# Low parts of units 5 to 7 moved from GpSimd to VectorE, and a new order of the low parts, the one-hots and the last heads' rows

### What does this kernel compute?

```python
def gnn(x, adj, W_seq, a1, a2, W_out, b_out):          # N = 2048, D = 512, H = 16 heads of 32
    seq = (x @ W_seq).reshape(N, H, DH)
    scores = einsum('nhd,d->hn', seq, a1)[:, :, None] + einsum('nhd,d->hn', seq, a2)[:, None, :]
    scores = leaky_relu(scores, 0.2) + (1.0 - adj)[None] * -65500.0
    hidden = einsum('hij,jhd->ihd', softmax(scores), seq).reshape(N, D)
    return elu(hidden @ W_out + b_out)
def ffn(x, Wg, W1, W2, W3):                            # E = 8 experts, hidden 1024, top 2
    top, idx = top_k(x @ Wg.T, 2)
    gating = sum(one_hot(idx, E) * softmax(top)[..., None], axis=-2)
    hidden = silu(x @ W1[e].T) * (x @ W2[e].T)         # for every expert e
    return sum over e of gating[:, e] * (hidden @ W3[e].T)
x = x + gnn(layernorm(x), adj, ...)
x = x + ffn(layernorm(x), ...)
```

### Which lines change?

The low parts of the up weights of units 6 and 7, and of the down weights of units 5 to 7, are made by VectorE; GpSimd keeps the down parts of units 0 to 4, and makes that of unit 4 before the power that the norm waits for. On VectorE the first two one-hots of the next group move from behind the first pair's product to behind the second pair's, and units 6 and 7 are split on either side of them. Units 0 and 1 are split in the last slot, ahead of that slot's sums, unit 2 right after the slots. ScalarE turns the last heads' rows into hidT (keep_hidT) before it splits unit 3.

```diff
--- before.py
+++ after.py
@@ -84,7 +84,7 @@
 PAIRS = UN // UPP
 PPE = UPE // UPP
 SPLIT_AT = {q - (3 if q < PAIRS // 3 else 2): (UPP * q, UPP * q + 1) for q in range(AHEAD // UPP, PAIRS)}
-ON_POOL = (6, 7)
+DN_POOL = 5
 UPR1, DNR1 = 4, 6
 OHT_RING = 3
 EPG = 2
@@ -338,7 +338,6 @@
         up_hi_ok = sem("up_hi_ok")
         dn_hi_ok = sem("dn_hi_ok")
         up_lo_ok = sem("up_lo_ok")
-        up_lo_pool = sem("up_lo_pool")
         dn_lo_ok = sem("dn_lo_ok")
         dn_lo_dve = sem("dn_lo_dve")
         up_done = sem("up_done")
@@ -446,18 +445,14 @@
 
         def up_there(eng, u):
 
-            by_pool = sum(v in ON_POOL for v in range(u + 1))
-            if u in ON_POOL:
-                eng.wait_ge(up_lo_pool, by_pool)
-            else:
-                eng.wait_ge(up_lo_ok, u + 1 - by_pool)
+            eng.wait_ge(up_lo_ok, u + 1)
 
         def down_there(eng, u):
 
-            if u < AHEAD:
+            if u < DN_POOL:
                 eng.wait_ge(dn_lo_ok, u + 1)
             else:
-                eng.wait_ge(dn_lo_dve, u + 1 - AHEAD)
+                eng.wait_ge(dn_lo_dve, u + 1 - DN_POOL)
 
         def turned_oh():
 
@@ -704,7 +699,7 @@
                 dve.wait_ge(up_hi_ok, u + 1)
                 uh, ul, dh, dl = places(u)
                 nc.vector.tensor_tensor(ul, raw_at(u)[:, 0:WUP], uh.bitcast(F32), ALU.subtract).then_inc(up_lo_ok, 1)
-                if u >= AHEAD:
+                if u >= DN_POOL:
                     dve.wait_ge(dn_hi_ok, u + 1)
                     nc.vector.tensor_tensor(dl, raw_at(u)[:, WUP:], dh.bitcast(F32), ALU.subtract).then_inc(dn_lo_dve, 1)
 
@@ -868,6 +863,8 @@
 
             def all_rows():
 
+                split_lo(6)
+                split_lo(7)
                 X_lows()
                 for u in range(UN):
                     hidden(u)
@@ -889,9 +886,13 @@
                         product(p)
                         if p >= 1:
                             hidden_low(p - 1)
-                        if i == 0 and e % EPG == 0 and e + EPG < E:
+                        if p == 0:
+                            split_lo(6)
+                        if i == 1 and e % EPG == 0 and e + EPG < E:
                             one_hot(e + EPG)
                             one_hot(e + EPG + 1)
+                        if p == 1:
+                            split_lo(7)
                         for u in SPLIT_AT.get(p, ()):
                             split_lo(u)
                     elif p == PAIRS:
@@ -946,6 +947,9 @@
             for n in range(SLOTS):
                 if n >= MIXED:
                     masks(n)
+                if n == SLOTS - 1:
+                    split_lo(0)
+                    split_lo(1)
                 if n in TAKE:
                     take_sums(TAKE[n])
                 if n in TAKE_AV:
@@ -960,8 +964,7 @@
                     uv_low(REST[n])
                 if n in MAKE:
                     uv_make(MAKE[n])
-            split_lo(0)
-            split_lo(1)
+            split_lo(2)
             for at in range(SLOTS, SLOTS + 8):
                 if at in TAKE_AV:
                     take_av(TAKE_AV[at])
@@ -970,7 +973,6 @@
                         combine(NG - 1, slice(0, HG - 1))
                     take_sums(TAKE[at])
             combine(NG - 1, slice(HG - 1, HG))
-            split_lo(2)
             split_lo(3)
             for k in range(RT):
                 x2(k)
@@ -1129,9 +1131,6 @@
             def split_lo(u):
 
                 uh, ul, dh, dl = places(u)
-                if u in ON_POOL:
-                    pool.wait_ge(up_hi_ok, u + 1)
-                    nc.gpsimd.tensor_tensor(ul, raw_at(u)[:, 0:WUP], uh.bitcast(F32), ALU.subtract).then_inc(up_lo_pool, 1)
                 pool.wait_ge(dn_hi_ok, u + 1)
                 nc.gpsimd.tensor_tensor(dl, raw_at(u)[:, WUP:], dh.bitcast(F32), ALU.subtract).then_inc(dn_lo_ok, 1)
 
@@ -1147,11 +1146,9 @@
                 nc.gpsimd.tensor_copy(unit_gates[:, t, 0:P], ident[:]).then_inc(unit_ok, 1)
             pool.wait_ge(x2_ok, 2 * RT - 1)
             split_lo(3)
+            split_lo(4)
             pool.wait_ge(var_ok, 1)
             nc.gpsimd.tensor_tensor(rs[:, 1, :], rs[:, 0, :], minus_half[:, 0:RT], ALU.pow).then_inc(rs_ok, 1)
-            pool.wait_ge(gate_dve, PLACED)
-            for u in range(4, AHEAD):
-                split_lo(u)
 
         @block.scalar
         def _(act):
@@ -1345,8 +1342,8 @@
             for u in range(3):
                 split_hi(u)
             keep_hidT(NG - 2)
+            keep_hidT(NG - 1)
             split_hi(3)
-            keep_hidT(NG - 1)
             for k in range(RT):
                 act.wait_ge(proj_ready, k + 1)
                 nc.scalar.activation(ez[:, k, :], bank[2 + k][:], ACT.Exp).then_inc(ez_ok, 1)
```

### What does the profiler show before the change?

The page is one execution under the profiler, slowest core; times in us unless marked ns, Lnnn a source line. Parts: engine busy times, 40 slices in busy tenths (PEclk is TensorE's granted clock), DMA queues, the critical chain, the costliest instruction groups (busy, mean ns, idle before and its releaser), DMA issues.

```text
span 348.6 us, 5946 instructions; the slowest of 8 cores (345.7 to 348.6 us)
## 1 busy us (share of the span) xinstructions
PE 326.5 (94%) x2034; PEld 265.2 (76%) x2034; DVE 296.5 (85%) x519; ACT 255.0 (73%) x488; POOL 127.6 (37%) x148
## 2 busy tenths in 40 slices
PE   6899799999999599999788799999999999999993
PEld 5567799998988488866456588888888888888882
DVE  2787799999999987749789999699899989999842
ACT  2594387869979999990774679497887879697820
POOL 2477077977868887781409300000000000000000
PEclk9999699999999999999999999999999999999999
DMA  5995810002110058304923999979999999999201
GB/s 146 334 316 68 55 38 2 0 18 18 15 32 15 18 181 240 125 0 153 305 85 129 316 327 355 324 240 302 324 325 343 281 331 326 330 324 319 84 0 68
DMA packets 18420, 62.86 MB, mean 180 GB/s; under 512 B 4289, under 2 KB 6353, under 8 KB 18130
## 3 DMA queue, kind: packets, MB, share of 16 engines
q1 hardware_dynamic: 16274, 61.91, 56.4%
q0 software_dynamic: 2112, 0.52, 2.9%
HBM read 63.46 MB, written 0.54 MB: 184 GB/s over the span
## 4 chain that ended last, share of the span: by engine, by line
PE 74%; DVE 10%; DMA 8%; issue 2%; POOL 2%; SPq 1%; ACT 1%; DVEq 0%
PE bank L1384 12%; PE bank L1385 12%; PE bank L1386 12%; PE bank L1440 9%; DMA xall<-x 7%; PE bank L1455 5%; PE bank L1416 5%; PE bank L1417 4%; PE bank L1418 4%; PE bank L1521 2%; DVE up_lo L706 2%; PE bank L1548 2%; DMA w_raw<-ffn_w 2%; DVE oh L816 2%; POOL mask L1115 1%
## 5 line engine op out<-in xcount | busy, mean ns | idle before, releaser
L706 DVE TENSOR_TENSOR up_lo<-w_raw,up_hi 128x1024 fp32r<-128x1024 f32 x62 | 79.0, 1277 | 4.3 <-ACT up_hi L1196 4.0
L1115 POOL TENSOR_SCALAR mask<-s_bc,s_big 128x256 uint8<-128x256 f32 x90 | 72.4, 804 | 17.1 <-PE bank L1440 9.1
L1180 ACT ACTIVATE mask<-s_bc,s_neg 128x256 fp8e5<-128x256 f32 x166 | 69.2, 496 | 5.3 <-PE bank L1440 4.8
L1196 ACT CAST up_hi<-w_raw 128x1024 fp32r<-128x1024 f32 x64 | 67.6, 1057 | 6.2 <-PE bank L1386 3.8
L1440 PE MATMUL bank<-uv,mask 128*128 128x198 bf16 x512 | 53.2, 247 | 3.5 <-DVE mask L651 1.9
L1440 PEld LDWEIGHTS bank<-uv,mask 128*128 128x128 fp8e5 x512 | 44.4, 97 | 14.1 <-DVE mask L651 2.8
L1384 PE MATMUL bank<-up_hi,Xe_hi 128*128 128x512 f32 x128 | 50.8, 397 | 0.6 <-DVE Xe_lo L823 0.6
L1386 PE MATMUL bank<-up_hi,Xe_lo 128*128 128x512 f32 x128 | 50.4, 394 | 0.0
L1385 PE MATMUL bank<-up_lo,Xe_hi 128*128 128x512 f32 x128 | 50.2, 392 | 0.0
L1197 ACT CAST dn_hi<-w_raw 128x512 fp32r<-128x512 f32 x64 | 40.0, 625 | 0.0
L651 DVE SCALAR_TENSOR_TENSOR mask<-mask,adj 128x256 int32<-128x256 int32 x64 | 32.0, 520 | 7.7 <-ACT mask L1180 5.5
(11 more groups left out here) (217 smaller groups left out, 639.5 us busy)
## 6 DMA issues: line engine op xcount, KB each, us to landing
w_raw<-ffn_w SPq DMA_DIRECT2D x64, 768.0 KB, 7.2
xall<-x SPq DMA_DIRECT2D x4, 512.0 KB, 9.2
xT_raw<-xT SPq DMA_DIRECT2D x2, 1024.0 KB, 15.1
xall<-x SPq DMA_DIRECT2D x2, 1024.0 KB, 21.2
s_bc<-s_rows SPq DMA_DIRECT2D x16, 128.0 KB, 4.1
w_seqT<-W_seqT SPq DMA_DIRECT2D x1, 1024.0 KB, 10.1
w_out<-W_out SPq DMA_DIRECT2D x1, 1024.0 KB
adj<-adjT POOLq DMA_DIRECT2D x4, 128.0 KB, 8.6
```

The source lines that it names most:

```text
L706: nc.vector.tensor_tensor(ul, raw_at(u)[:, 0:WUP], uh.bitcast(F32), ALU.subtract).then_inc(up_lo_ok, 1)
L1115: last = nc.gpsimd.tensor_scalar(mask[:, n % RING, k, :].bitcast(U8), s1_bc[:, h % S1_RING, :], BIG, s2_big[:, BJ * b + k, h:h + 1], ALU.m ...
L1180: last = nc.scalar.activation(mask[:, n % RING, k, :], s1_bc[:, h % S1_RING, :], ACT.Identity, scale=-1.0, bias=s2_neg[:, BJ * b + k, h:h ...
L1196: nc.scalar.copy(uh, raw_at(u)[:, 0:WUP]).then_inc(up_hi_ok, 1)
```

### How fast was the old version?

| | before |
|---|---|
| time, median of 3 runs | 349.89 us (349.69 to 351.35) |
| the profiled execution: its time, span | 350.47 us, 348.6 us |
| TensorE, VectorE, ScalarE, GpSimd busy | 94%, 85%, 73%, 37% of the span |
| up_lo on VectorE (128x1024), x62 | mean 1277 ns |
| dn_lo on VectorE (128x512), x56 | mean 683 ns |
| 184 to 198 us: TensorE, VectorE, GpSimd busy | 11.27, 14.00, 10.61 of 14.00 us |
| 198 to 238 us: TensorE, VectorE, GpSimd busy | 40.00, 36.54, 0.00 of 40.00 us |
| 198 to 238 us: share of the DMA engines, GB/s | 0.93, 313 |

### What happened to the run time?

The kernel now needs 1.1% less time.

The kernel after takes 346.58 us (345.78 to 347.58, 6 runs), the one before beside it 350.47 us (349.31 to 351.35, 6 runs). The ratio is 0.9887, with a 95% interval of 0.9864 to 0.991: 3.9 us less.

The account below looks back on a forecast made before the run. Two places were taken to set the end: ScalarE's order in the projection and the first expert's opening, with TensorE gapless from 198 us. 0.5 plus 2.73 less 0.7 is 2.5 us, from 349.89 to about 347.3 us, between 346.0 and 348.9.

Parts of the forecast that it names:

- the main cause: First expert's opening: GpSimd making low parts stretches VectorE's two up_lo and four one-hots; about 2.8 and 3.7 us would go.
- the 0.5 us ahead of the experts: Projection: hidT kept 1.25 us sooner, about 0.6 us reaching the norm; unit 4's early down part may take 0.2 back.
- The rival: Opening: stretching comes from ScalarE or loads, VectorE's 4.6 us become some 8, kernel about 353 us; slower given 0.06.
- The removal of both waits: First expert's opening: TensorE's waits of 0.40 and 2.33 us for the product and h_lo both go.
- The gain of the opening: First expert's opening: 2.73 us from TensorE's two waits, less 0.7 us of waiting back.
- The 0.7 us given back: After the one-hots: VectorE behind, units 7, 8 and 9 ahead of pair 2's product; 0.7 us of waiting back.

### Why was the prediction right, and where it missed?

The forecast was 347.3 us, 2.6 us less than the 349.89 us known then, within 346.0 to 348.9, and faster by over 0.5% with 0.72. Measured were 346.58 us, 3.9 us less than the kernel before beside it (350.47 us). The direction and the main cause were right. That the time came as near is in part luck: the opening of the first expert gave 1.1 us more than forecast, and the 0.5 us ahead of the experts never came.

**The main cause was named rightly.** While GpSimd made the low parts of units 5 to 7, VectorE needed 5.40 us for two up_lo that take 2.35 without it, and 4.83 us for one-hots that take 1.11. TensorE waited 0.40 and 2.33 us behind them. With the edits of the opening alone, and all ahead of the expert layer as before, the kernel took 347.84 us against 351.76 (ratio 0.9875), so they make the whole gain, as far as the intervals tell. With the low parts on VectorE but the one-hots in their old place it took 348.26 us (0.9891), and the one-hots took 1.11 us in that place: the cause is GpSimd's work, not the order. The rival, that the stretching came from ScalarE or the loads and would stretch what VectorE takes over, fell too: in the kernel after the one-hots took 1.11 us with ScalarE busy throughout and a DMA share of 1.03, where they had taken 4.83 at 1.01.

**The removal of both waits** was right to the full 2.7 us. The forecast put it down to both edits. Moving the low parts alone removes both waits; the new order alone, with GpSimd's load left in place, leaves the 0.4 us wait and about 0.5 us of the long one, and gained 0.57% (349.51 us against 351.76).

**The gain of the opening was sized too small**: forecast at 2.73 us less 0.7. It measures 3.8 us, 14.30 to 10.48 us on the mean of the cores. Two terms were missing. The first is about 0.4 us on every core: on core 6, which the forecast read and which kept the full clock, the stretch fell by 3.13 us (13.61 to 10.48) and not by the waits' 2.73. The waits are counted from the modelled end of a matmul (0.39 us), but without a wait the next one starts 0.23 us behind its start, so they delay TensorE by 0.56 and 2.49 us. The second is TensorE's clock, 0.7 us on the mean. On four of the eight cores the matmuls behind the wait started 0.43 us apart instead of 0.23, at a granted clock of 0.57 over 4 us, which cost 1.3 us more; on a fifth the clock fell 1.3 us later, and most of its loss lies behind the stretch. With matmuls put into the wait all eight ran at full clock behind it. As the time is that of the slowest core, this term weighs more than its mean: an estimate from these stretches, less the 0.5 us given back below, is 2.6 us for a core at full clock and 4.0 us for one of the four.

**The 0.7 us given back** by VectorE's being behind is about 0.4 us: the rest of the kernel takes 151.75 us instead of 151.37, or 0.5 us if the core whose clock fell late in the kernel before (152.31) is left out. One transposition of the next expert's hidden rows now waits for VectorE on every core, 0.12 to 0.14 us and on one core 0.50, where before none waited; the rest of it isn't traced.

**The 0.5 us in front of the experts was the step that failed.** The forecast took the 1.25 us by which ScalarE kept the last heads' rows late from the slowest core, and expected 0.6 of it, less 0.2, to reach the end (its sum has 0.5). In that execution the copy was on time on five of the eight cores, and its lateness 0.3 us on the mean. The edit does what it says: in both executions with it the copy follows within 0.05 us on all 16 cores, where it had come up to 1.5 us late on 16 of 40. But two things cost as much. The split of unit 3 stands between the copy and the exponential, which begins 1.73 us behind the copy on every core and not 1.58; the shortest this part takes on a core is now 19.72 us, not 19.52. And on cores 1 and 3 of the kernel after VectorE, with units 0 to 2 in front of it, came over 1 us late to the last sums. The timeline of core 3 of the kernel after:

```profile
152.50 4.89 POOL L1135 TENSOR_TENSOR dn_lo<-w_raw,dn_hi 128x512 fp32r<-128x512 f32 x3
...
152.52 1.53 DVE L646 SCALAR_TENSOR_TENSOR mask<-mask,adj 128x256 int32<-128x256 int32 x1 [0.92 <-POOL mask L1117]
...
153.98 4.49 DVE L701 TENSOR_TENSOR up_lo<-w_raw,up_hi 128x1024 fp32r<-128x1024 f32 x2
...
162.47 0.56 DVE L652 TENSOR_REDUCE sums<-bank 128x132 f32<-128x396 f32 x1
...
164.36 0.44 PE L1462 MATMUL bank<-ident,hid 128*128 128x128 f32 x2 [1.90 <-DVE hid L668]
```

Beside three down parts of GpSimd the last mask takes 1.53 us (0.43 on six cores) and the two up_lo 4.49. The last sums start at 162.47 though TensorE was done at 160.70, and it then waits 1.90 us. It is the interference of the opening once more, in front of the work that ends last. The 4.49 us alone don't do it: on core 7 the same two took 4.51 us, the mask 0.43, and TensorE waited 0.17 us, as on four others. In sum the part takes 20.22 us instead of 19.85, which is within what it varies by when it is unchanged (19.85 to 20.24 in five executions), so that neither a gain nor a loss is shown. With these edits alone the kernel did gain 0.64% (349.58 us against 351.94), but in the opening, 12.61 us instead of 14.30: they also take one down part off GpSimd there.

### What carries over to other kernels?

Where two engines' rows are longer while they overlap than when they run alone, read the cost from the overlap, not from the busy shares: to take 4.6 us of work over from GpSimd made VectorE sooner done (on core 6, done up to unit 7 at 10.0 us after the first up matmul, where before, without that work, it had made the one-hots and the second product only at 11.8 us). Several edits can cure the same wait, so their gains measured one by one (here 1.1% for the low parts, 0.6% for the order and 0.6% for the part ahead, against 1.1% in full) aren't to be added. And read a wait on all cores and in more than one execution: what a stretch costs behind it differed between cores by 1.3 us, and how late a step is by up to 1.5 us, while the slowest core of one execution was taken for all.

### What did the runs show of the hardware?

- A VectorE instruction that began beside a running subtraction of GpSimd ended only behind it: on core 6 of the kernel before, one-hots that take 0.34 us alone took 0.97, 2.46 and 1.30 us, each ending 0.08 us after GpSimd's. VectorE's product act_g, with one input in PSUM, took 0.41 us with and without GpSimd beside it.
- A wait of 2.3 us of TensorE, behind a busy stretch with a wait of 0.4 us in it, was followed by the lower clock on five cores of eight in the same execution, on four at once and on one 1.3 us later, and by full clock on the other three. A wait of 1.33 us in the same place was followed by it on none.
- The same can follow the wait for the last heads' rows. With the opening alone changed, core 2 waited 1.78 us there, its next four matmuls of the projection took 3.62 us instead of 1.98, and the granted clock was 0.60 between 167 and 170 us. In the kernel after, core 1 waited 1.38 us and then 0.46, the four took 2.93 us, and the clock was 0.50 between 166 and 168 us; core 3 waited 1.90 and 0.46 us and kept the full clock. So the length of the last wait alone doesn't tell.
